# x in halves of tokens, four load pieces, its store on another queue, and block 0's keys and values in turn

## What was changed

Each block of x lies in memory as two halves of 256 tokens, each with all 32 feature chunks, and stays so in `XB`, `xnd` and `XN`; matmuls and element-wise operations take the two halves of a chunk as one operand with two runs of 256. A block is loaded in four pieces of 8 chunks. The first half, which is what `xnd` keeps, is one contiguous 16 KB run per partition, stored from ScalarE's queue instead of SyncE's. Block 0 is done as statistics 0, keys 0, values 0 to 3, statistics 1, values 4 to 7, and then every block has keys and values in turn. The second block's load is issued between the two halves of Wv.

```diff
+        def fchunk(x, c):
+            return x.rearrange("p (h c t) -> p c h t", h=2, c=NCD)[:, c]
+        def spread(row):
+            return row.rearrange("p (h t) -> p h t", h=2).unsqueeze(2).to_broadcast([128, 2, 8, 256])
+        def two(x):
+            return x.rearrange("p (h t) -> p h t", h=2)
...
 # SyncE
-            def store_xn(tb):
-                e.wait_ge(dv_xn, 4 * (tb + 1))
-                e.dma_start(out=xnd[tb].rearrange("p (c t) -> p c t", c=NCD),
-                            in_=XB[tb % 2][:].rearrange("p (c t) -> p c t", c=NCD)[:, :, 0:256]
-                            ).then_inc(st_xn[tb % 2], 16)
...
-                        e.dma_start(out=dst[:, :, 256 * hi:256 * (hi + 1)],
-                                    in_=xnd[tb].rearrange("p (c t) -> p c t", c=NCD)).then_inc(ld_xn[sl], 16)
+                        e.dma_start(out=XN[sl][:, hi * 8192:(hi + 1) * 8192], in_=xnd[tb]).then_inc(ld_xn[sl], 16)
...
 # GpSimd, load_x
-                for h in range(2):
-                    e.dma_start(out=XB[b][:, h * 8192:(h + 1) * 8192],
-                                in_=xTt[tb][:, h * 8192:(h + 1) * 8192]).then_inc(ld_x[b][h], 16)
+                dst = XB[b][:].rearrange("p (h c) -> p h c", h=2)
+                src = xTt[tb].rearrange("p (h c) -> p h c", h=2)
+                for i in range(4):
+                    e.dma_start(out=dst[:, :, i * 2048:(i + 1) * 2048],
+                                in_=src[:, :, i * 2048:(i + 1) * 2048]).then_inc(ld_x[b][i], 16)
...
-            load_x(1)
             for h in range(2):
+                if h:
+                    load_x(1)
...
 # VectorE, stats
-                    e.tensor_tensor(x3, x3, m_sb.unsqueeze(1).to_broadcast([128, 8, TW]),
-                                    ALU.subtract).then_inc(dv_sub, 1)
+                    x4 = xb[:].rearrange("p (h c t) -> p h c t", h=2, c=NCD)[:, :, 8 * i:8 * (i + 1), :]
+                    e.tensor_tensor(x4, x4, spread(m_sb), ALU.subtract).then_inc(dv_sub, 1)
...
 # ScalarE
-                e.activation(stsq[c % 2], XB[b][:, c * TW:(c + 1) * TW], AF.Square).then_inc(act_sq, 1)
+                e.activation(two(stsq[c % 2]), fchunk(XB[b][:], c), AF.Square).then_inc(act_sq, 1)
...
             def keys(tb):
+                e.wait_ge(dv_xn, 4 * (tb + 1))
+                e.dma_start(out=xnd[tb], in_=XB[tb % 2][:, 0:8192]).then_inc(st_xn[tb % 2], 16)
...
             keys(0)
+            for j in range(4):
+                value(0, j)
             for c in range(NCD):
                 square(1, c)
             rstd(1)
-            keys(1)
-            values(0)
-            values(1)
-            for tb in range(2, NTB):
+            for j in range(4, 8):
+                value(0, j)
+            for tb in range(1, NTB):
                 keys(tb)
                 values(tb)
...
 # TensorE; the order of its blocks is changed in the same way
-                    m = e.matmul(half[i % 2], wk_sb[g][:, c * 128:(c + 1) * 128],
-                                 XB[tb % 2][:, c * TW:(c + 1) * TW], start=(c == 0), stop=(c == NCD - 1))
+                    m = e.matmul(two(half[i % 2]), wk_sb[g][:, c * 128:(c + 1) * 128],
+                                 fchunk(XB[tb % 2][:], c), start=(c == 0), stop=(c == NCD - 1))
```

More of the change, by code:

```diff
@@ L240, in build_program @@
         ld_const = sem("ld_const")
-        ld_x = [[sem(f"ld_x{b}{h}") for h in range(2)] for b in range(2)]
+        ld_x = [[sem(f"ld_x{b}{h}") for h in range(4)] for b in range(2)]
         ld_cs = sem("ld_cs")
@@ L369, in load_xn @@
                     s = 2 * p + sl
-                    dst = XN[sl].rearrange("p (c t) -> p c t", c=NCD)
                     for hi in range(2):
                         tb = 7 - s if hi else s
-                        e.dma_start(out=dst[:, :, 256 * hi:256 * (hi + 1)],
-                                    in_=xnd[tb].rearrange("p (c t) -> p c t", c=NCD)).then_inc(ld_xn[sl], 16)
+                        e.dma_start(out=XN[sl][:, hi * 8192:(hi + 1) * 8192], in_=xnd[tb]).then_inc(ld_xn[sl], 16)
             def load_csq(p):
@@ L394, in sync_prog @@
             load_cs(0)
[L395 to L402, removed]
-            for tb in range(2, NTB):
-                store_xn(tb)
+            for tb in range(NTB):
                 store_k(tb)
@@ L521, in stats @@
                 for i in range(4):
-                    x3 = xb[:, i * 4096:(i + 1) * 4096].rearrange("p (c t) -> p c t", c=8)
-                    e.tensor_tensor(x3, x3, m_sb.unsqueeze(1).to_broadcast([128, 8, TW]),
-                                    ALU.subtract).then_inc(dv_sub, 1)
+                    x4 = xb[:].rearrange("p (h c t) -> p h c t", h=2, c=NCD)[:, :, 8 * i:8 * (i + 1), :]
+                    e.tensor_tensor(x4, x4, spread(m_sb), ALU.subtract).then_inc(dv_sub, 1)
                     if i == 0:
@@ L527, in stats @@
                     e.wait_ge(dv_sub, 4 * n + i + 1)
-                    e.tensor_tensor(x3, x3, r_sb.unsqueeze(1).to_broadcast([128, 8, TW]),
-                                    ALU.mult).then_inc(dv_xn, 1)
+                    e.tensor_tensor(x4, x4, spread(r_sb), ALU.mult).then_inc(dv_xn, 1)
             def kmax(i):
@@ L554, in keys @@
                 kmax(tb * NKV + NKV - 1)
-            stats(0)
-            keys(0)
-            stats(1)
-            keys(1)
-            for tb in range(2, NTB):
+            for tb in range(NTB):
                 stats(tb)
@@ L720, in square @@
                 k = n * NCD + c
-                if c % 16 == 0:
-                    e.wait_ge(ld_x[b][c // 16], 16 * (n // 2 + 1))
+                if c % 8 == 0:
+                    e.wait_ge(ld_x[b][c // 8], 16 * (n // 2 + 1))
                 if n and c == 0:
@@ L739, in keys @@
                     e.wait_ge(dv_k, i + 1)
-                    if g < 2:
-                        e.wait_ge(dv_xn, 4 * (tb + 1))
                     if i >= 2:
@@ L754, in values @@
             def values(tb):
-                with_stats = tb >= 1 and tb + 1 < NTB
+                with_stats = tb + 1 < NTB
                 for j in range(8):
@@ L860, in stats @@
                 b = n % 2
-                if c % 16 == 0:
-                    e.wait_ge(ld_x[b][c // 16], 16 * (n // 2 + 1))
+                if c % 8 == 0:
+                    e.wait_ge(ld_x[b][c // 8], 16 * (n // 2 + 1))
                 if c == 0 and n:
                     e.wait_ge(dv_var, n)
-                e.matmul(Pv[0][:], onec[:], XB[b][:, c * TW:(c + 1) * TW],
+                e.matmul(two(Pv[0][:]), onec[:], fchunk(XB[b][:], c),
                          start=(c == 0), stop=(c == NCD - 1))
@@ L879, in key @@
                 if g == 0:
-                    for h in range(2):
+                    for h in range(4):
                         e.wait_ge(ld_x[tb % 2][h], 16 * (tb // 2 + 1))
@@ L903, in value @@
                 with_stats = tb >= 1 and tb + 1 < NTB
+                t0 = (jt // 2) * 8192 + (jt % 2) * 128
                 todo = v_stats(j) if with_stats else []
@@ L909, in value @@
                         e.wait_ge(ld_wv[hf][c // 16], 16)
-                    m = e.matmul(half[2 + v % 2], XB[tb % 2][:, c * TW + jt * 128:c * TW + (jt + 1) * 128],
+                    m = e.matmul(half[2 + v % 2], XB[tb % 2][:, t0 + c * 256:t0 + c * 256 + 128],
                                  wv_sb[hf][:, c * 512:(c + 1) * 512], start=(c == 0), stop=(c == NCD - 1))
@@ L913, in value @@
                         m.then_inc(pe_v, 1)
-                    if j == 0 and c == 20 and tb:
+                    if j == 0 and c == 20:
                         knorm(tb * NKV + NKV - 1)
@@ L921, in tensor_prog @@
             keys(0)
-            knorm(NKV - 1)
+            for j in range(4):
+                value(0, j)
             for c in range(NCD):
                 stats(1, c)
-            keys(1)
-            for j in range(8):
+            for j in range(4, 8):
                 value(0, j)
-            for j in range(8):
-                value(1, j)
-            for tb in range(2, NTB):
+            for tb in range(1, NTB):
                 keys(tb)
@@ L948, in qpiece @@
                 for c in range(c0, c1):
-                    m = e.matmul(dst, ring[i % 4][:, c * 128:(c + 1) * 128],
-                                 XN[sl][:, c * TW:(c + 1) * TW], start=(c == 0), stop=(c == NCD - 1))
+                    m = e.matmul(two(dst), ring[i % 4][:, c * 128:(c + 1) * 128],
+                                 fchunk(XN[sl], c), start=(c == 0), stop=(c == NCD - 1))
                 if c1 == NCD:
@@ L1028, in gate @@
                     for c in range(NCD):
-                        m = e.matmul((Qb, Mb)[sl][0:8, :], wrt[:, c * 8:(c + 1) * 8],
-                                     XN[sl][:, c * TW:(c + 1) * TW], start=(c == 0), stop=(c == NCD - 1))
+                        m = e.matmul(two((Qb, Mb)[sl][0:8, :]), wrt[:, c * 8:(c + 1) * 8],
+                                     fchunk(XN[sl], c), start=(c == 0), stop=(c == NCD - 1))
```

(10 more changed lines are left out.)

## The program it belongs to

```python
xn = layernorm(x)
q, k, v = xn @ Wq, xn @ Wk, xn @ Wv            # heads; q and k then get rotary embedding
attn = softmax(causal(q @ k.T / sqrt(128)))    # k, v repeated for 4 query heads
s = (attn @ v) @ Wo
scores = 8 * softmax(xn @ Wr.T + br)           # 8 experts
g = silu(2 * sum_h scores_h * ((xn @ A_h.T) @ B_h.T))
out = x + s * g
```

## The kernel as it stood

| | |
|---|---|
| timed, median of 2 runs | 4935.53 us (4703.57 to 5167.5) |
| the profiled execution's own time | 4520.29 us |
| its span (slowest core) | 4518.8 us |
| PE busy | 4012.0 us, 89% |
| PE weight loads | 1744.5 us, 39% |
| VectorE busy | 2315.1 us, 51% |
| ScalarE busy | 1816.2 us, 40% |

### Its profile

The page is one execution under the profiler, slowest core; times in us unless marked ns, Lnnn a source line. Parts: engine busy times, 40 slices in busy tenths (PEclk is TensorE's granted clock), DMA queues, the critical chain, the costliest instruction groups (busy, mean ns, idle before and its releaser), DMA issues.

```text
span 4518.8 us, 55626 instructions; the slowest of 8 cores (4500.7 to 4518.8 us)
## 1 busy us (share of the span) xinstructions
PE 4012.0 (89%) x17662; PEld 1744.5 (39%) x18020; DVE 2315.1 (51%) x2597; ACT 1816.2 (40%) x2172; POOL 67.5 (1%) x131
## 2 busy tenths in 40 slices
PE   4488888999999888899889988898888799999999
PEld 1133334444444333343333433343333244444444
DVE  2141243332426777878786677777778611111111
ACT  2202212222015666666675566666666600000000
POOL 0000000000000000000000000000000000000000
PEclk9798999999999999999999999999999999999999
DMA  9512333213451222222242122222222264444442
GB/s 160 97 36 47 77 73 71 62 32 73 117 130 29 58 56 57 43 57 57 55 128 51 35 47 52 43 52 61 47 58 42 112 165 112 112 112 109 110 110 75
DMA packets 121863, 340.88 MB, mean 75 GB/s; under 512 B 9840, under 2 KB 61168, under 8 KB 100848
## 3 DMA queue, kind: packets, MB, share of 16 engines
q0 software_dynamic: 18288, 153.17, 19.8%
q1 hardware_dynamic: 103296, 184.14, 12.6%
HBM read 406.54 MB, written 83.89 MB: 109 GB/s over the span
## 4 chain that ended last, share of the span: by engine, by line
PE 64%; DVE 13%; issue 8%; ACT 7%; DMA 5%; another core or an unknown queue 2%; DVEq 0%; ACTq 0%; SPq 0%
PE qbank L949 10%; PE pSA L1106 10%; PE pSB L1106 10%; PE pSB L910 9%; PE pSA L889 7%; PE pv L997 6%; DVE XB L674 5%; ACT R L836 5%; DMA kfs<-ko 4%; PE pSB L975 3%; PE pSA L975 3%; PE pv L868 1%; DVE R L658 1%; PE pv L865 1%
## 5 line engine op out<-in xcount | busy, mean ns | idle before, releaser
L674 DVE TENSOR_TENSOR XB<-XB,R 128x1024 f32<-128x1024 f32 (+1 forms) x840 | 1028.7, 1225 | 238.8 <-ACT R L836 182.5
L949 PE MATMUL qbank<-R,XB 128*128 128x512 bf16 x3769 | 963.2, 380 | 22.9 <-ACT XB L787 19.1
L997 PE MATMUL pv<-R 128*128 128x512 bf16 x2127 | 657.4, 390 | 176.6 <-DVE R L658 88.8
L836 ACT ACTIVATE R<-pSB,negB 128x1024 bf16<-128x1024 f32 x544 | 604.2, 1111 | 319.9 <-PE pSB L975 304.5
L836 ACT ACTIVATE R<-pSA,negB 128x1024 bf16<-128x1024 f32 x544 | 602.9, 1108 | 252.7 <-PE pSA L975 201.7
L949 PEld LDWEIGHTS qbank<-R,XB 128*128 128x128 bf16 x3840 | 370.1, 98 | 493.5 <-issue 64.5
L889 PE MATMUL pSA<-XB,R 128*128 128x512 bf16 x2008 | 467.4, 390 | 29.6 <-DVE XB L528 26.9
L910 PE MATMUL pSB<-R,XB 128*128 128x512 bf16 x2006 | 474.8, 381 | 2.1
L1106 PE MATMUL pSA<-R,XB 128*128 128x512 bf16 x2007 | 451.5, 380 | 2.2
L1106 PE MATMUL pSB<-R,XB 128*128 128x512 bf16 x2006 | 449.9, 379 | 2.2
L997 PEld LDWEIGHTS pv<-R 128*128 128x128 bf16 x2176 | 200.9, 99 | 490.9 <-issue 300.7
(11 more groups left out here) (104 smaller groups left out, 2616.6 us busy)
## 6 DMA issues: line engine op xcount, KB each, us to landing
XB<-Wq POOLq DMA_DIRECT2D x64, 1024.0 KB, 8.2
XB<-xTt POOLq DMA_DIRECT2D x16, 2048.0 KB, 28.6
XB<-Wo POOLq DMA_DIRECT2D x32, 1024.0 KB, 9.0
XB<-xqt SPq DMA_DIRECT2D x128, 256.0 KB, 3.0
yqT<-XB SPq DMA_DIRECT2D x128, 256.0 KB, 3.9
xnd<-XB SPq DMA_DIRECT2D x8, 2048.0 KB, 35.8
R<-xnd SPq DMA_DIRECT2D x8, 2048.0 KB, 18.3
aod<-XB SPq DMA_DIRECT2D x32, 512.0 KB, 2.9
```

Of the source, the lines that this page charges most:

```text
L674: e.tensor_tensor(dst, src, P, ALU.add).then_inc(dv_acc, 1)
L836: e.activation(PP[k % NB], pS[k % 2][:], AF.Exp, bias=negB[seg % 2][:, 0:1], scale=ISQ).then_inc(act_e, 1)
L949: m = e.matmul(dst, ring[i % 4][:, c * 128:(c + 1) * 128], XN[sl][:, c * TW:(c + 1) * TW], start=(c == 0), stop=(c == NCD - 1))
L997: m = e.matmul(Pv[j % 2][:], vb[seg % 2][:, kt * 128:(kt + 1) * 128], PP[k % NB][:, i * 512:(i + 1) * 512], start=(t == 0 and i == 0), sto ...
```

## Timing with the edit

Faster: a run takes 3.6% less time than it did.

The changed kernel takes 0.964 of the time of before (95% interval 0.9625 to 0.9655), 3.6% less. What is left took 4350.3 to 4364.0 us with the change and 4517.1 to 4526.6 us before it, about 163 us apart. The profiled execution after took 4355.86 us (4520.29 before).

A forecast was written before the change was run, and what follows sets the result against it. In the first stage TensorE was taken as the limit, let down by waits. Terms 65+55+13+14+5+5 = 157 us off the profiled 4520.3 us gave a forecast of 4360 us, range 4300 to 4500.

The forecast's parts named there:

- What cost the time: First stage: norm matmul waits 130.4 us because key stores share SyncE's queue with the x store in 512-byte pieces.
- Taking the store off the queue: First stage: x store off SyncE's queue and in whole rows, so the seven later norm waits nearly vanish: 65 us.
- Later blocks: Norm matmul waits of about 9.9 us in each of seven later blocks nearly vanish: minus 65 us, some 5 left.
- The hole of block 0: Block 0's 61.1 us norm matmul wait is filled by keys and half the values while weights arrive: 55 us.
- The order: Values 4 to 7 cover block 1's normalisation, 13 us; block 2's earlier load removes 14 us wait, 5 us idle.
- The start: Start of block 0: first statistics begin on a quarter of x, minus 5 us.
- The way it could have ended slower: Matmuls reading two runs of 256 columns lose 35 ns each; some 6,700 cost 235 us, ending near 4600 us.
- A faster reload of x later: Attention and output stages: the faster reload of normalised x is hidden there, with no gain counted.

## Afterwards

### Why the prediction was right

The forecast was 4360 us and faster by over 2%; the executions compared took 4350 to 4364 us, 0.964 of before. The total was right, and so was the wait it rested on. The shares of the parts were not, and that they summed to the measured gain was luck: the later blocks gave less than forecast, the start more.

- **What cost the time: right.** The forecast read the norm matmul's wait (a small ones matmul that sums a key's squares; 130.4 us in the first stage) as key stores held up behind the store of normalised x in SyncE's queue. The main cause of the gain is that this store is written in whole rows instead of 512-byte pieces. In a kernel that has everything else of the change but keeps the store on SyncE's queue, and takes 4345 us, cutting the store into 512-byte pieces again raised the time to 4516.5 us, more than all that the change brings; the store then needed 40.7 us to land in a later block instead of 20.6, and TensorE waited 195.4 us on keys that could not leave. Whole rows are not enough alone: with x loaded in two pieces instead of four, 86 of the 163 us are lost. The Trainium skill, "DMA: Bandwidth & Descriptors", section "Queues, rings and completion order", says that a DMA engine takes turns between queues by packets; the trace agrees in direction, since fewer packets in SyncE's queue meant an earlier end of it while the load ran (20.6 against 40.7 us). It does not show one turn for one of the profile's packets, and one row goes against it: the store in 512-byte pieces needed 36.4 us beside a load of 288 packets and 40.7 us beside one of 1088.
- **Taking the store off the queue: wrong as a main cause.** Moving it to ScalarE's queue in the kernel before, pieces and all, gave only 0.9903, some 44 us: it closed the hole of block 0 (longest norm wait 8.6 us to 200 us, from 61.1), but a later block still took 137.3 us against 140.0. In the changed kernel the move costs: with the store back on SyncE's queue the time was 0.961 of before, not 0.964, as the store of values ahead of the keys lands in 11.0 us with two queues at work and in 23.5 us with three. The same page's section "Issuing engines are not separate DMA queues" says that DMAs from all engines share the same DMA engines, and that starting them from several engines saves only the time to issue them. The 12 us lost agree; the 44 us gained do not, and the measurement decides: a key store is not held up by a slow store of another queue as it is by one of its own.
- **Later blocks: right in kind, too large.** Forecast was 65 us from seven blocks, with 5 us left. The norm waits of the six blocks 2 to 7 fell from 65.3 to 19.3 us, and the stage gained 51.1 us there; block 1, the seventh, had only 4.0 us to give. The step that failed was that nothing stands in the way once the x store is gone: the value store does, for 23.5 us. The smaller load pieces, which the forecast counted only for the start, decide how long: with x loaded in two pieces the value store needed 36.3 us, a block took 140.8 us, as before the change, and the kernel 4442 us, 0.9825.
- **The hole of block 0 (55 us): right size, wrong filler.** It was to be filled by the values of block 0 while weights arrive. In the old order, with everything else changed, the norm matmul waited only 5.2 us up to 200 us; in the new order, with the store in 512-byte pieces, TensorE had a hole of 84.8 us. The hole vanished because key stores no longer stood behind a store that needed 82.0 us to land.
- **The order (13 us of normalisation, 14 and 5 us of the load of block 2): too large.** The wait for the normalised x fell by 13.7 us and the load's wait vanished, but the kernel in the old order took only 10 us more (4365 to 4371 us), and without the move to ScalarE's queue 20 us more (4364 against 4345 us). In the old order a load wait of 8.7 us was left of the 13.8 of before, and the norm matmul waited 25.4 us instead of 33.9, so the new order gives a part of its gain back there.
- **The start (5 us): mis-sized.** The first matmul waits for the small constants, which land among the first pieces of x. It came at 42.02 us before, at 31.2 us with two pieces of two runs each, and at 19.56 us with four: 22.5 us.
- **The way it could have ended slower**, matmuls with operands of two runs losing 35 ns each (a price that no row gives), did not happen: the query matmul is 380 ns in both traces, the key matmul 388 ns against 390. The normalisation operations (2285 and 2292 ns) did not change either. A faster reload of x later was rightly given nothing: after the first stage both kernels need about 3245 us.

### What to carry to other kernels

When an engine waits for a small store, look at what stands ahead of it in its queue and at what the other queues move at that moment, in packets and not in bytes alone: 2 MB as 4096 packets of 512 bytes held the queue for 40.7 us, as whole rows for 20.6 us, beside the same load. Make bulky stores whole rows, and issue the loads that run beside them in more and smaller pieces. A further queue for the bulky store gained some 44 us while that store was in 512-byte pieces, and lost 12 us once it was whole, as it then slowed another store that the keys wait for. Issuing the keys ahead of the bulky store, or on a queue of their own, was not tried.

### What was not expected of the hardware

- How a load is divided decides how fast a store of another queue gets through, but not in step with the packets. The 4 MB of x took 288 packets in the old layout, 544 in two pieces and 1088 in four. Beside an x store on ScalarE's queue, the 512 KB value store needed 34.0 us (288, x store in 512-byte pieces), 36.3 us (544, whole rows) and 23.5 us (1088, whole rows). With two pieces it landed when the load did. Whether the number of pieces or the length of their runs counts was not separated.
- Whether a third active queue hurts depends on the load. With x loaded in four pieces it more than doubled the value store's time, 11.0 to 23.5 us, while the x store, in its own queue, went from 20.6 to 9.0 us; in the kernel before, with two pieces, it took the value store from 30.8 to 34.0 us only.
- A store in 512-byte pieces is not slow by itself: once the load beside it had ended, SyncE's queue moved 348 GB/s.
- Beside the weight loads the x store of block 0 needed 82.0 us in 512-byte pieces in the kernel before, 107.0 us with x loaded in four pieces, and 18.7 us in whole rows.
- Constants of at most 32 KB took 42 us to arrive beside the first loads of x, 31.2 us when those loads had runs of half the length, and 19.6 us when there were also four pieces instead of two.
